# Keys and values of the next group of heads loaded in the first two blocks of a group; last stage with projections a pair further ahead and six buffers of sums

## The edit

In the attention stage `pieces(it)` says how many heads' keys, differences and values have been asked for by the end of block `it`. Two heads are now loaded in each of the first two blocks of a group and none in the other two, with all keys ahead of the differences and these ahead of the values. In the last stage there are six buffers of sums. Projections and sums run two pairs ahead, four of them stand ahead of the loop, and the order of work on every engine follows. The store of the last sequence's inverse denominators is issued ahead of the loads of heads from block 4 on. The arithmetic is unchanged.

```diff
+SUMS = 6
@@ stage_attend, sync
+            def pieces(it):
+                return min(G + it // QB * G + G // 2 * min(it % QB + 1, 2), UNITS * G) if it >= 0 else G
             def body(it):
                 sp.wait_ge(s_st, unit(it * CH, 0) + 1)
                 sp.wait_ge(s_vc, (it // QB) * CH + CH)
-                if it + G < ITS:
-                    inputs.load_k(sp, it + G)
-                    inputs.load_kd(sp, it + G)
-                    inputs.load_v(sp, it + G)
+                now = range(pieces(it - 1), pieces(it))
+                for n in now:
+                    inputs.load_k(sp, n)
+                for n in now:
+                    inputs.load_kd(sp, n)
+                for n in now:
+                    inputs.load_v(sp, n)
...
-                sp.wait_ge(s_k, K_INC * min(it + G + 1, ITS))
-                sp.wait_ge(s_kd, K_INC * min(it + G + 1, ITS))
-                sp.wait_ge(s_v, V_INC * min(it + G + 1, ITS))
+                sp.wait_ge(s_k, K_INC * pieces(it))
+                sp.wait_ge(s_kd, K_INC * pieces(it))
+                sp.wait_ge(s_v, V_INC * pieces(it))
@@ stage_mix
-        x1 = [sb(f"m_x1{n}", [P, TT, C]) for n in range(4)]
+        x1 = [sb(f"m_x1{n}", [P, TT, C]) for n in range(SUMS)]
@@ stage_mix, sync
+            inputs.store_inverse(sp, B - 1)
             for blk in range(4, 6):
                 inputs.load_heads(sp, blk)
...
+            for blk in range(4, 6):
+                inputs.load_x(sp, blk)
+            for blk in range(6, 8):
+                inputs.load_heads(sp, blk)
+            sp.wait_ge(inputs.s_rden[B - 1], DMA)
+            for blk in range(BLOCKS):
                 back(blk)
-            back(BLOCKS - 1)
+                if blk + 6 < BLOCKS:
+                    inputs.load_x(sp, blk + 6)
+                if blk + 8 < BLOCKS:
+                    inputs.load_heads(sp, blk + 8)
@@ stage_mix, gpsimd
-            for blk in range(2, 4):
+            for blk in range(2, 6):
                 inputs.heads(pool, blk)
                 inputs.add_to_x(pool, blk)
             for blk in range(0, BLOCKS, 2):
...
+                more = blk + 6 < BLOCKS
                 finish(blk)
-            finish(BLOCKS - 1)
+                if more:
+                    inputs.heads(pool, blk + 6)
+                finish(blk + 1)
+                if more:
+                    inputs.add_to_x(pool, blk + 6)
+                    inputs.heads(pool, blk + 7)
+                    inputs.add_to_x(pool, blk + 7)
@@ stage_mix, vector
+            residual(2)
+            inputs.invert(dve, B - 1)
             dve.wait_ge(s_rest, 2)
-            for blk in range(2):
-                shift(blk)
-            inputs.invert(dve, B - 1)
+            shift(0)
+            residual(3)
+            shift(1)
+            means(1)
+            newton(1)
             for blk in range(0, BLOCKS, 2):
-                more = blk + 2 < BLOCKS
-                if more:
-                    residual(blk + 2)
-                    residual(blk + 3)
-                    means(blk // 2 + 1)
-                    newton(blk // 2 + 1)
                 gated(blk)
-                if more:
+                if blk + 4 < BLOCKS:
+                    residual(blk + 4)
+                if blk + 2 < BLOCKS:
                     shift(blk + 2)
                 gated(blk + 1)
-                if more:
+                if blk + 4 < BLOCKS:
+                    residual(blk + 5)
+                if blk + 2 < BLOCKS:
                     shift(blk + 3)
+                if blk + 4 < BLOCKS:
+                    means(blk // 2 + 2)
+                    newton(blk // 2 + 2)
@@ stage_mix, tensor
-            for blk in range(2):
+            for blk in range(3):
                 proj(blk)
             te.wait_ge(s_id, 2)
-            for blk in range(2):
-                turned(blk)
+            turned(0)
+            proj(3)
+            turned(1)
             for blk in range(0, BLOCKS, 2):
-                more = blk + 2 < BLOCKS
-                if more:
-                    proj(blk + 2)
+                more = blk + 4 < BLOCKS
                 key(blk)
-                if more:
-                    proj(blk + 3)
                 receptance(blk)
                 value(blk)
                 receptance(blk + 1)
                 key(blk + 1)
+                if blk + 2 < BLOCKS:
+                    turned(blk + 2)
                 if more:
-                    turned(blk + 2)
+                    proj(blk + 4)
                 value(blk + 1)
+                if blk + 2 < BLOCKS:
+                    turned(blk + 3)
                 if more:
-                    turned(blk + 3)
+                    proj(blk + 5)
```

More of the change, by code:

```diff
@@ L1169, in finish @@
                 vy.wait(pool, blk, "gated")
-                gy.done(pool.tensor_tensor(y[blk % 2][:, :, :], y[blk % 2][:, :, :], x1[blk % 4][:, :, :], ALU.add))
+                gy.done(pool.tensor_tensor(y[blk % 2][:, :, :], y[blk % 2][:, :, :], x1[blk % SUMS][:, :, :], ALU.add))
             gy.start(pool)
             make_identity(pool, ident, s_id)
-            for blk in range(2, 4):
+            for blk in range(2, 6):
                 inputs.heads(pool, blk)
@@ L1177, in _ @@
             for blk in range(0, BLOCKS, 2):
[L1178 to L1183, removed]
-                finish(blk)
-            finish(BLOCKS - 1)
+                more = blk + 6 < BLOCKS
+                finish(blk)
+                if more:
[5 more added lines that the diff above has]
+                    inputs.add_to_x(pool, blk + 7)
         @block.scalar
@@ L1194, in normalise @@
                     at_t = blk % 2 * TT + t
-                    an.done(ac.activation(xn[blk % 2][:, t, :], x1[blk % 4][:, t, :], ACT.Identity,
+                    an.done(ac.activation(xn[blk % 2][:, t, :], x1[blk % SUMS][:, t, :], ACT.Identity,
                                           bias=work[:, 5, at_t:at_t + 1], scale=work[:, 2, at_t:at_t + 1]))
@@ L1257, in residual @@
                 gf.wait(dve, blk, "xb")
-                if blk >= 4:
-                    gy.wait(dve, blk - 4, "y")
+                if blk >= SUMS:
+                    gy.wait(dve, blk - SUMS, "y")
                 for b in range(2):
                     pf.wait(dve, blk, ("proj0", "proj")[b])
-                    dx.done(dve.tensor_tensor(rows_of(x1[blk % 4][:, 2 * b:2 * b + 2, :]), psum[:, OUT + b, :],
+                    dx.done(dve.tensor_tensor(rows_of(x1[blk % SUMS][:, 2 * b:2 * b + 2, :]), psum[:, OUT + b, :],
                                               rows_of(x_sb[s][:, 2 * b:2 * b + 2, :]), ALU.add))
@@ L1265, in residual @@
                     dx.wait(dve, blk, f"x1{t // 2}")
-                    ln.done(dve.bn_stats(stats[:, s * TT + t, :], x1[blk % 4][:, t, :]))
+                    ln.done(dve.bn_stats(stats[:, s * TT + t, :], x1[blk % SUMS][:, t, :]))
             def means(pair):
```

## The program it belongs to

```python
h = layernorm(x)
q, k, v = (h @ W.T + b for each of Wq, Wk, Wv)      # 16 heads of 16 channels
attn = softmax(q @ k.T * 4.0)                       # 2048 x 2048 for each head
x = x + (attn @ v) @ Wo.T + bo
h = layernorm(x)
prev = h shifted by one token (zeros at the start of a sequence)
xr, xk = mu * h + (1 - mu) * prev                   # with mu_r and mu_k
x = x + sigmoid(xr @ W_r.T) * (relu(xk @ W_k.T) ** 2 @ W_v.T)
```

## The kernel as it stood

| | |
|---|---|
| time, median of 3 | 3116.02 us (3113.9 to 3117.88) |
| profiled execution | 3118.89 us, its span 3117.1 us |
| TensorE matmuls busy | 2846.1 us, 91% |
| VectorE busy | 2599.1 us, 83% |
| ScalarE busy | 2513.1 us, 81% |
| GpSimd busy | 330.2 us, 11% |
| DMA | 124.89 MB, mean 40 GB/s |

### Profiler output for the unedited kernel

One profiled execution on the slowest core, in us unless ns is written; L12 is line 12 of the kernel. 1 busy time (PEld: TensorE's weight loads), 2 busy tenths in 40 slices (PEclk: granted clock), 3 DMA queues, 4 the chain that ended last, 5 costly groups with the idle time before them and its releaser, 6 DMA issues. The chain is left out here.

```text
span 3117.1 us, 68431 instructions
## 1 busy us (share of the span) xinstructions
PE 2846.1 (91%) x25812; PEld 1036.5 (33%) x25812; DVE 2599.1 (83%) x5088; ACT 2513.1 (81%) x2767; POOL 330.2 (11%) x497
## 2 busy tenths in 40 slices
PE   8999898989898989999898989898989898996888
PEld 5542232223232222222232322222223222225676
DVE  7769898989898989989898989898989898954664
ACT  5659898989898988989898989798979898994444
POOL 6750000000000000000000000000000000004441
PEclk9999999999999999999999999999999999998999
DMA  5640000000000000000000000000000000024441
GB/s 182 206 143 15 16 20 20 20 20 20 20 20 20 20 20 13 23 15 20 20 20 20 20 20 20 20 20 12 21 18 20 20 20 20 8 58 133 116 121 41
DMA packets 135307, 124.89 MB, mean 40 GB/s; under 512 B 49872, under 2 KB 117328, under 8 KB 134992
## 3 DMA queue, kind: packets, MB, share of 16 engines
q1 hardware_dynamic: 134992, 120.52, 12.9%
HBM read 72.75 MB, written 47.19 MB: 38 GB/s over the span
## 5 line engine op out<-in xcount | busy, mean ns | idle before, releaser
L663 ACT ACTIVATE a_p<-psum 128x1024 f32<-128x1024 f32 x2048 | 1988.8, 1023 | 331.6 <-PE psum L886 222.6
L745 DVE TENSOR_REDUCE a_mx<-psum 128x1 f32<-128x512 f32 x3092 | 1970.4, 685 | 276.2 <-PE psum L934 260.5
L963 PE MATMUL psum<-a_p,a_vst 128*32 128x256 f32 (+1 forms) x15872 | 1260.6, 402 | 5.8 <-ACT a_p L663 0.9
L934 PE MATMUL psum<-a_ks,a_qs 48*128 48x512 f16 x3594 | 710.9, 386 | 179.9 <-issue 104.4
L886 PE MATMUL psum<-a_qs,a_ks 50*128 50x512 f16 x4096 | 809.3, 387 | 17.3 <-ACT a_p L663 9.1
L963 PEld LDWEIGHTS psum<-a_p,a_vst 128*32 128x32 f32 x15872 | 343.1, 109 | 620.5 <-issue 513.3
L934 PEld LDWEIGHTS psum<-a_ks,a_qs 48*128 48x128 f16 x3594 | 212.8, 93 | 689.9 <-issue 603.2
L886 PEld LDWEIGHTS psum<-a_qs,a_ks 50*128 50x128 f16 x4096 | 203.5, 93 | 531.1 <-ACT a_p L663 297.7
L740 DVE CUSTOM_DVE_ANT_0 a_copied<-psum,a_copied 128x512 f32<-128x512 f32 x502 | 326.8, 689 | 47.4 <-PE psum L934 33.6
L607 POOL COPY a_vst<-a_vin 128x64 f32<-128x64 f32 x256 | 60.0, 238 | 2387.8 <-PE psum L963 2387.8
L672 ACT ACTIVATE a_copied<-psum 128x1024 f32<-128x1024 f32 x251 | 258.4, 1030 | 15.2 <-PE psum L900 15.0
(11 more groups left out here) (101 smaller groups left out, 1286.6 us busy)
## 6 DMA issues: line engine op xcount, KB each, us to landing
a_qs<-q_parts SPq DMA_DIRECT2D x384, 32.0 KB, 2.2
sums<-a_o SPq DMA_DIRECT2D x256, 34.0 KB
p_x<-x SPq DMA_DIRECT2D x16, 512.0 KB, 5.4
q_parts<-p_parts SPq DMA_DIRECT2D x16, 512.0 KB, 3.1
v_rows<-p_v SPq DMA_DIRECT2D x16, 512.0 KB, 2.8
k_parts<-p_parts SPq DMA_DIRECT2D x16, 512.0 KB, 3.9
a_ks<-k_parts SPq DMA_DIRECT2D x64, 128.0 KB
a_vin<-v_rows SPq DMA_DIRECT2D x64, 128.0 KB, 8.2
```

Of the source, the lines that this page charges most:

```text
L663: ac.activation(p_sb[:, c % 2, 2 * half:2 * half + 2, :], psum[:, at:at + 2, :], ACT.Exp, scale=SCALE).then_inc(s_exp, 1)
L745: dve.tensor_reduce(mx[:, q, kb:kb + 1], psum[:, bank(at), :], AX.X, ALU.max).then_inc(s_mx, 1)
L934: te.matmul(psum[:, bank(slot(n, par)), :], qs[row:row + SR, pit % QRING, at:at + P], keys, start=True, stop=True).then_inc(s_sp, 1)
L963: mm = te.matmul(psum[32 * g:32 * g + 32, O, at:at + width], v_st[:, c, g, :], p_sb[:, c % 2, g, at:at + width], start=(c == 0), stop=(c = ...
```

## On the chip

Run time went down by 5.3%.

The kernel takes 2948.23 us (median, 2946.41 to 2952.06) against 3114.96 us for the kernel before in the same rounds: a ratio of 0.9465, 95% interval 0.9449 to 0.9482. That is 166.7 us less.

The account below looks back on a forecast made before the run. TensorE was taken to set the pace of the attention blocks; 3116 us less 149 us in the attention and 9 us in the last stage gave 2958 us, range 2942 to 2985 us.

Parts of the forecast that it names:

- The gap belongs to the last head's keys and vanishes whole.: Attention, fourth block of a group: TensorE's 7.04 us stand awaits the next group's last head's keys; issuing them earlier removes it.
- The attention saves 15 times the 9.9 us that one block had lost, 149 us.: Attention: fifteen gaps, each costing its block 48.06 - 38.13 = 9.9 us, should go, saving 149 us.
- The other 2.9 us of a lost block are a lower clock after the gap.: Attention, fourth block: loss beyond the gap, 2.9 us of 9.9 us, was put down to a lower granted clock.
- The doubled loads have time to land and delay only a store that has slack.: Attention: loads doubled in two blocks of four have most of a block to land and delay only the output store.
- The last stage gives 9 us, 15 us of waits less about 6 us for a longer start and a last pair without projections.: Last stage: projections further ahead end TensorE's wait for VectorE's sum, 15 us; start and last pair give back about 6.
- the predicted 3 us for each steady pair: Last stage: a pair takes 33.82 us against about 30 us of TensorE's own work; some 3 us of wait should go.
- five pairs were counted: Last stage: the saving of some 3 us was expected in each of about five pairs, 15 us.

## Review

### Why the prediction was right, with two of its terms off

The main cause of the outcome is an idle gap of TensorE that the change removes. In the attention stage TensorE computes the scores whose maxima it needs more than a block ahead of their use. In the fourth block of each group of heads it reaches the keys of the next group's last head a few microseconds after SyncE has issued their load. In the kernel before it then stood for about 7 us each time, 97.4 us in 14 gaps counted from 400 us on, and 7.0 us in one before. With both heads' loads moved to the first two blocks of a group there is no such gap, and the fifteen fourth blocks take 38.2 to 38.9 us where they took 46.6 to 48.7 us. With this part alone the kernel took 2975.9 us against 3115.6 us. With only the fourth head's keys and their differences issued one block earlier, and values and queries left where they were, it took 2978.0 us: it is the late issue of these two loads, and not the other loads of that moment, that cost the time.

**The gap belongs to the last head's keys and vanishes whole.** Right, though the keys are not the only load that holds TensorE there. The trace before named no releaser ("issue"), and the reading rested on the order of issues and on the program's waits. The run with the keys alone moved confirms it, and adds what the prediction did not say: the differences of the keys land just as late, and with the keys early TensorE stands 3.6 us for them instead. That kernel took 3066.3 us; moving the keys alone brings 49 of the 140 us.

**The attention saves 15 times the 9.9 us that one block had lost, 149 us.** Too large: it measured 140.6 us. The number of gaps was right, but the loss of one group was taken for all. The blocks lose 8.3 to 10.5 us, 9.4 us in the mean. The gap is the same each time, 6.9 to 7.0 us where the trace has it, but the clock of 0.50 behind it lasts 3.8 us in one case (block loses 8.4 us), 6.8 us in another (9.9 us) and 8.7 us in a third (10.5 us).

**The other 2.9 us of a lost block are a lower clock after the gap.** Right: the granted clock is 0.50 from 518 to 524 us, and a pair of matmuls takes 0.61 us there and 0.39 us later. What the three blocks just named lose beyond their gaps, 1.4, 2.9 and 3.6 us, grows with the time at the low clock.

**The doubled loads have time to land and delay only a store that has slack.** Right: after the change no load of the attention holds TensorE for more than 0.7 us at a time, and no block became longer by more than 0.4 us.

**The last stage gives 9 us, 15 us of waits less about 6 us for a longer start and a last pair without projections.** Too small: it gives 26.7 us in the traces of the kernels before and after, and with the last stage alone changed the time fell by 29.9 us (in the trace of that kernel the stage is 28.8 us shorter). The mechanism was right. TensorE waited for VectorE's sum with x, which stood behind the shifts. From the first product with the key weights to the end, the waits of TensorE before (in total, times, longest) are

```profile
PE psum L1351 <- DVE m_x L1262: 18.3, 7, 4.5
PE psum L1351 <- ACT m_ka L1222: 11.5, 8, 2.2
PE psum L1381 <- DVE m_y L1319: 1.1, 1, 1.1
```

and after

```profile
PE psum L1394 <- DVE m_y L1327: 6.5, 7, 1.9
PE psum L1364 <- ACT m_ka L1230: 3.5, 2, 2.2
```

that is 30.9 us against 10.0 us. The chain of waits after shows a pair of blocks, from one product with the key weights that waits for the gated sum to the next:

```profile
2785.37 3.67 PE psum L1394 x8
...
2816.07 3.67 PE psum L1394 x8
```

It takes 30.70 us, where a pair took 33.82 us before, so the predicted 3 us for each steady pair was right. Two sizes were wrong. First, five pairs were counted; the waits for the sum stood in seven and those for the squares (`m_ka`) in all eight, and the first two pairs before took 35.5 and 35.3 us, with a granted clock of 0.95 and 0.96 in them, which is 1.00 after. Second, nothing like 6 us was given back. From the last output copy to the first product with the key weights it went from 37.3 to 39.0 us, 1.7 us, though this stretch now holds a fourth projection; and from the first product with the key weights of the last pair to its last product with the value weights it took 19.7 us in both kernels. From the first product with the key weights of all to the start of the last product with the value weights it went from 257.4 to 228.9 us, 28.5 us less; the waits are 20.9 us of it, the projection that moved ahead 3.5 us, and the rest, about 4 us, fits the clock of the first two pairs.

The two errors, 8 us too much in the attention and 18 us too little in the last stage, partly cancel; the total of 158 us less was off by 9 us. That it came this close is in part luck.

### What to carry to other kernels

When one block in four is longer, look at what is issued at its start and who uses it first: an engine that works ahead of the others sets the deadline of a load, and a buffer that is free earlier lets the load be issued well before. Find all loads that share the deadline, since moving one only uncovers the next. Price a gap of TensorE by the block's length with and without it, over several gaps, and not by the idle time alone.

### What was not expected

- The loads are small and land late. In the kernel with the keys alone moved, one head's differences, 32 + 16 KB, released TensorE 7.8 us after their first issue; in the kernel before, the gap at the keys, 128 + 64 KB, ended 9.8 us after theirs (508.28 to 518.09). The Trainium skill (DMA: Bandwidth & Descriptors, Anatomy of one DMA) fits a DMA of GpSimd's path by about 2.0 us plus bytes over 436 GB/s; by that, an estimate from the page, each of these loads would land in under 2.5 us. The loads here are issued by SyncE, and their measured times are over three times that, so for them the measurement decides. They are issued in a row with the values, whose 128 KB land in 8.2 us by the median of the page before, and the queries, whose 32 KB land in 2.2 us. So size alone does not explain the delay; which part of it is the shape of the pieces and which is the crowd was not tried.
- In the steady part of the last stage's loop TensorE now waits at one place, for VectorE's gated product, 6.5 us in seven times and 1.9 us at most. Ahead of it some of VectorE's instructions take longer while GpSimd works. That the one causes the other was not tried. In the timeline after, the two mixes for `m_xr` take 1.41 us in one place and 3.49 us in another, where GpSimd's sum L297 runs:

```profile
2797.41 1.41 DVE L1318 SCALAR_TENSOR_TENSOR m_xr<-m_xT,m_restmr,m_xr 128x512 f32<-128x512 f32 x2
...
2808.09 3.49 DVE L1318 SCALAR_TENSOR_TENSOR m_xr<-m_xT,m_restmr,m_xr 128x512 f32<-128x512 f32 x2
2808.36 2.67 POOL L297 TENSOR_TENSOR m_x<-m_x,m_bo 128x1024 f32<-128x1024 f32 x1 [0.75 <-DMA m_x<-x]
```
